# Rebuilding an eight-core transformer layer: interleaved query slices, resident K/V weights, token-major outputs and softmax sums off TensorE

## The edit

The kernel is rewritten. (1) A core owns 32 of the 128 tokens of every block; the key order inside a block is rotated so that its own 32 come first, and causality needs only four masked pieces per group of four blocks. (2) The K and V weights are loaded once into 128 KB per partition; one block is prepared while the last is projected; keys are made for four blocks at a time, values directly token-major. (3) The transposed own tokens are copied by GpSimd, stored and read back, so queries need no second preparation; their matmuls are placed between attention steps. (4) A score tile is up to 1,024 wide (two key blocks); VectorE adds the exps in f32, GpSimd splits the sum into two bf16 halves, two ones-matmuls per unit sum over partitions, and ScalarE inverts by Ln and Exp; masks are applied by GpSimd. (5) Dense and down use the activations as the stationary operand and give token-major results; their norms run behind the last two output chunks.

Lines marked ... are left out of the diff.

```diff
-    wtape = nc.dram_tensor("wtape", [NSLAB, 128, IC, 128], F32, kind="ExternalInput").ap()
-    wsl = sb("wsl", [128, 3, IC2, 128], BF16, _st_off + 512)
-    QDR = nc.dram_tensor("QDR", [KVH, G, 128, TPC], BF16).ap()
...
+UNITS = [(kv, g) for kv in range(KVH) for g in range(NG - 1, -1, -1)]
+TILES = [(u, kv, g, t) for u, (kv, g) in enumerate(UNITS) for t in range(2 + 2 * g)]
+NT = len(TILES)
...
+def fill_until(n):
+    kv, r = n // NTK, n % NTK + 1
+    if kv < KVH - 1:
+        return 4 * IC + kv * 8 * IC + min(8 * IC, (8 * IC * r) // (NTK - 3))
+    t4 = 50
+    return 4 * IC + kv * 8 * IC + min(4 * IC, (4 * IC * r + t4 - 1) // t4)
...
+    wv = sb("wv", [128, 2, IC, 512], BF16, 0)
+    wk = sb("wk", [128, KVH, IC, 128], BF16, 64 * KB)
...
+        def turn_x(b, q):
+            if q == 0:
+                t.wait_ge(s_nm, b + 1)
+            turn(4 * b + q, xn[b % 2][:, q // 2, 1024 * (q % 2):1024 * (q % 2 + 1)])
+
+        def value_part(b, h, turning):
+            e = ev_v(b, h)
+            t.wait_ge(s_te, 4 * (b + 1))
+            if e >= 4:
+                t.wait_ge(s_ev, e - 3)
             for i in range(IC):
+                if b == 0 and i % 4 == 0:
+                    t.wait_ge(s_wv[8 * h + i // 4], 16)
+                if turning is not None and i % 8 == 0:
+                    turn_x(turning, i // 8)
+                mm = t.matmul(pp[:, e % 4, :], xnt[:, xslot(b), i, :], wv[:, h, i, :],
                               start=(i == 0), stop=(i == IC - 1))
+            mm.then_inc(s_acc, 1)
+
+        def key_part(g, h, turning):
+            e = ev_k(g, h)
+            s0 = 0 if g % 2 == 0 else 1
+            t.wait_ge(s_ev, e - 3)
+            if g == 0:
+                t.wait_ge(s_wk[h], 16)
+            for i in range(IC):
+                if turning is not None and i % 8 == 0:
+                    turn_x(turning, i // 8)
+                mm = t.matmul(pp[:, e % 4, :], wk[:, h, i, :], xnt[:, s0:s0 + 4, i, :],
+                              start=(i == 0), stop=(i == IC - 1))
+            mm.then_inc(s_acc, 1)
+
+        t.wait_ge(s_const, 32)
...
+        for g in range(NG):
+            if g == 0:
+                for k in range(4):
+                    value_part(k, 0, k + 1 if k < 3 else None)
+                for k in range(4):
+                    value_part(k, 1, None)
+            else:
+                for k in range(4):
+                    b = 4 * g + k
+                    value_part(b, 0, b + 1 if k < 3 else None)
+                    value_part(b, 1, None)
+            for h in range(KVH):
+                key_part(g, h, 4 * g + 4 if (g < NG - 1 and h == (4 if g == 0 else 1)) else None)
...
+            mm = t.matmul(pp[:, bank, :], wq[:, h, i, :],
+                          xto[:, 16 * half:16 * half + 16, 32 * i:32 * (i + 1)],
+                          start=(i == 0), stop=(i == IC - 1))
...
+                t.matmul(pp[:, b0, :], key(ka), qs, start=True, stop=True, skip_group_check=True)
+                mm = t.matmul(pp[:, b0 + 1, :], key(kb), qs, start=True, stop=True, skip_group_check=True)
...
+        def total(u):
+            t.wait_ge(s_hl, 2 * u + 2)
+            if u == 0:
+                t.wait_ge(s_qev, 4)
+            else:
+                t.wait_ge(s_lnr, u)
+            t.matmul(pp[:, 6, :], onesb, shi, start=True, stop=False)
+            t.matmul(pp[:, 6, :], onesb, slo, start=False, stop=True).then_inc(s_sum, 1)
...
+        for n in range(NT):
+            if n + 1 < NT:
+                scores(n + 1)
+            for x in range(done, fill_until(n)):
+                query_matmul(x)
+            done = fill_until(n)
+            weigh(n)
...
+        def dense_matmul(c, pos, i, bank):
+            n = 8 * c + i // 4
+            blk = NPOS - 1 - pos
+            return t.matmul(pp[:, bank, :], attn[:, i, 128 * blk:128 * (blk + 1)],
+                            ring[:, n % 16, i % 4, :], start=(i == 0), stop=(i == IC - 1), skip_group_check=True)
...
+                    if pos >= 2 and c == 6 and i % 8 == 4:
+                        if pos == 2 and i == 4:
+                            t.wait_ge(s_de, 48)
+                        turn_y(pos - 2, i // 8)
+                    mm = dense_matmul(c, pos, i, aa % 6)
...
+        def invert(u):
+            s.wait_ge(s_sum, u + 1)
+            if u >= 1:
+                s.wait_ge(s_att, u)
+            s.activation(rec, pp[:, 6, :], AF.Ln).then_inc(s_lnr, 1)
+            s.wait_ge(s_lnr, u + 1)
+            s.activation(rec, rec, AF.Exp, scale=-1.0).then_inc(s_rec, 1)
...
+            src = pp[:, 2 * (n % 2):2 * (n % 2) + 2, :].rearrange("p b c -> p (b c)")
+            s.activation(pex[:, n % 3, 0:w], src[:, 0:w], AF.Exp,
                          bias=bsb[:, SHIFT_COL:SHIFT_COL + 1]).then_inc(s_exp, 1)
...
+                v.tensor_tensor(ac[:, :, :], ac[:, :, :], ex[:, :].rearrange("p (a c) -> p a c", a=2),
+                                ALU.add).then_inc(s_add, 1)
...
+            v.tensor_tensor(dst, pp[:, (a + 2) % 8, :], bias, ALU.add).then_inc(s_oe, 1)
+            v.wait_ge(s_oe, a + 1)
+            return v.bn_stats(sty[:, pos, 6 * c:6 * c + 6], dst)
...
+        for h in range(2):
+            for c in range(8):
+                g.dma_start(wv[:, h, 4 * c:4 * c + 4, :], wvd[h, c]).then_inc(s_wv[8 * h + c], 16)
+        for h in range(KVH):
+            g.dma_start(wk[:, h, :, :], wkd[h]).then_inc(s_wk[h], 16)
+        for b in range(NBLK):
+            g.wait_ge(s_te, 4 * (b + 1))
...
+            g.tensor_copy(ownst, xnt[:, xslot(b), :, 0:32]).then_inc(s_own, 1)
...
+        def split(u):
+            g.wait_ge(s_add, ADD_AFTER[last_tile(u)])
+            if u >= 1:
+                g.wait_ge(s_sum, u)
+            g.tensor_copy(shi, acc[:, u % 2, 0, :]).then_inc(s_hl, 1)
+            g.wait_ge(s_hl, 2 * u + 1)
+            g.tensor_tensor(slo, acc[:, u % 2, 0, :], shi, ALU.subtract).then_inc(s_hl, 1)
...
+        for u in range(len(UNITS)):
+            n = TILE0[u]
+            g.wait_ge(s_exp, n + 1)
+            g.tensor_tensor(pex[:, n % 3, 0:128], pex[:, n % 3, 0:128], mask2[:, 0:128],
+                            ALU.mult).then_inc(s_msk, 1)
...
+            g.tensor_tensor(pex[:, n % 3, 384:640], pex[:, n % 3, 384:640], mask2,
+                            ALU.mult).then_inc(s_msk, 1)
+            if u >= 1:
+                split(u - 1)
...
+                    for hf in (1, 0):
+                        sy.dma_start(xto[:, 16 * hf:16 * hf + 16, :],
+                                     XNO[16 * hf:16 * hf + 16].rearrange("b p f -> p b f")).then_inc(s_xt[hf], 16)
...
+        order = [(s + k) % 4 for k in range(4)]
+        xbc = np.ascontiguousarray(xr[:, order].reshape(NBLK, 128, D))
+        xoc = np.ascontiguousarray(xr[:, s].reshape(NPOS, 128, D))
+        actual = np.concatenate([np.arange(32) + 32 * o for o in order])
+        keep = (actual[:, None] <= 32 * s + np.arange(32)[None, :]).astype(np.float32)
...
```

More of the change, by code:

```diff
@@ L8 @@
 from concourse.bass_utils import run_bass_kernel_spmd
+from contextlib import ExitStack
 F32 = mybir.dt.float32
 BF16 = mybir.dt.bfloat16
-U8 = mybir.dt.uint8
 AF = mybir.ActivationFunctionType
@@ new lines, with last_tile @@
+D = 4096
+IC = 32
+NBLK = 32
+NG = 8
+KVH = 8
+G = 4
+MC = 32
+NPOS = 8
+QSCALE = float(1.0 / np.sqrt(128.0))
+EXP_SHIFT = -25.0
+EPS_COL = 2 * MC
+SHIFT_COL = 2 * MC + 1
+NBC = 2 * MC + 2
+KB = 1024
+UNITS = [(kv, g) for kv in range(KVH) for g in range(NG - 1, -1, -1)]
+TILES = [(u, kv, g, t) for u, (kv, g) in enumerate(UNITS) for t in range(2 + 2 * g)]
+NT = len(TILES)
+TILE0 = [0]
+for _kv, _g in UNITS:
+    TILE0.append(TILE0[-1] + 2 + 2 * _g)
+NTK = TILE0[NG]
+def last_tile(u):
+    return TILE0[u + 1] - 1
@@ new lines, in tile_of, with early_copy, count_early, adds_of_tile_done @@
+def tile_of(kv, g, t):
+    return TILE0[kv * NG + (NG - 1 - g)] + t
+def early_copy(u):
+    return UNITS[u][1] in (1, 2)
+def count_early(u):
+    return sum(1 for v in range(u + 1) if early_copy(v))
+ADD_AFTER = []
+_c = 0
+for _u, _kv, _g, _t in TILES:
+    _c += 3 if _t == 1 else 1
+    ADD_AFTER.append(_c + (1 if (_g >= 1 and _t == 1 + 2 * _g) else 0))
+    _c = ADD_AFTER[-1]
+def adds_of_tile_done(n):
+    u, kv, g, t = TILES[n]
+    return ADD_AFTER[n] - (1 if (g >= 1 and t == 1 + 2 * g) else 0)
@@ new lines, with xslot @@
+NQ = 8 * KVH
+def fill_until(n):
[4 more added lines that the diff above has]
+    return 4 * IC + kv * 8 * IC + min(4 * IC, (4 * IC * r + t4 - 1) // t4)
+Q_DONE_AT = {}
+for _n in range(NT):
+    _lo = fill_until(_n - 1) if _n else 4 * IC
+    for _k in range(_lo // IC, fill_until(_n) // IC):
+        Q_DONE_AT.setdefault(_n, []).append(_k)
+def xslot(b):
+    g, k = b // 4, b % 4
+    return 4 if (g % 2 == 1 and k == 0) else k
@@ new lines, in slot_before, with kpos, ev_v, ev_k @@
+def slot_before(b):
+    for p in range(b - 1, -1, -1):
+        if xslot(p) == xslot(b):
+            return p
+    return -1
+def kpos(kb):
+    g, k = kb // 4, kb % 4
```

(281 more changed lines are left out.)

1048 lines of the change are left out of this document (495 added, 553 removed).

## The computation

```python
x = x + _layernorm(attn(_layernorm(x)))                  # x: 2 x 4096 x 4096, f32
x = x + _layernorm(ffn(_layernorm(x)))
# attn: qkv = q @ w_qkv.T  (32 query heads, 8 key/value heads, head size 128)
scores = jnp.einsum('bskgd,btkd->bkgst', qh, kh) * scale
scores = jnp.where(causal, scores, jnp.finfo(scores.dtype).min)
probs = jax.nn.softmax(scores, axis=-1)
attn = jnp.einsum('bkgst,btkd->bskgd', probs, vh)
return attn @ w_dense.T
# ffn, all of width 4096
x12 = jnp.einsum('bsk,mk->bsm', x, w12) + b12
x1, x2 = jnp.split(x12, 2, axis=-1)
x4 = jax.nn.silu(x1) * x2
return jnp.einsum('bsm,nm->bsn', x4, w3) + b3
```

## Where the time went without the edit

| | |
|---|---|
| time, two runs | 5714.06 and 5363.68 us (median 5538.87) |
| profiled execution | 5362.69 us, span 5361.1 us |
| granted TensorE clock of the cores | 0.912 to 0.913 |
| PE busy | 4178.1 us (78%), 20096 matmuls |
| DVE / ACT / POOL busy | 1186.7 / 972.7 / 242.6 us |

### Its profile

One profiled execution on the slowest core, in us unless ns is written; L12 is line 12 of the kernel. 1 busy time (PEld: TensorE's weight loads), 2 busy tenths in 40 slices (PEclk: granted clock), 3 DMA queues, 4 the chain that ended last, 5 costly groups with the idle time before them and its releaser, 6 DMA issues.

```text
span 5361.1 us, 53710 instructions; the slowest of 8 cores (5350.6 to 5361.1 us)
## 1 busy us (share of the span) xinstructions
PE 4178.1 (78%) x20096; PEld 1902.3 (35%) x20096; DVE 1186.7 (22%) x1552; ACT 972.7 (18%) x1603; POOL 242.6 (5%) x463
## 2 busy tenths in 40 slices
PE   1882972973964999788888888881599999988881
PEld 1431432432432444333333333331244444433330
DVE  5005005015014000244343300007300000011116
ACT  0000000000000000678888800000000000000000
POOL 0000000000000000000000000000000000000000
PEclk9995995995986999999999999995799999999996
DMA  4443442543542555322222133334344444433335
GB/s 126 83 82 130 80 93 110 90 99 104 89 106 93 95 97 94 91 65 65 61 70 72 35 55 64 64 58 92 77 76 75 79 77 74 78 63 63 63 63 192
DMA packets 204502, 448.19 MB, mean 84 GB/s; under 512 B 79280, under 2 KB 136624, under 8 KB 194016
## 3 DMA queue, kind: packets, MB, share of 16 engines
q0 software_dynamic: 65760, 243.41, 27.9%
q1 hardware_dynamic: 132736, 117.46, 7.2%
q10 hardware_dynamic: 5760, 83.89, 4.3%
HBM read 637.65 MB, written 50.33 MB: 128 GB/s over the span
## 4 chain that ended last, share of the span: by engine, by line
PE 66%; DVE 13%; ACT 11%; issue 6%; DMA 3%; ACTq 0%; DVEq 0%; SPq 0%; POOL 0%; POOLq 0%
PE pp L193 57%; ACT psl L370 9%; DVE stats L394 6%; PE pt L202 5%; DVE xnscr L407 2%; DVE xnT L403 2%; PE pp L272 2%; PE pp L248 1%; DMA xscr<-xb 1%; PE pp L274 1%; DVE psl L443 1%; DMA wsl<-wtape 1%; DVE ydst L491 1%; ACT ydst L378 1%; ACT vstage L352 1%
## 5 line engine op out<-in xcount | busy, mean ns | idle before, releaser
L193 PE MATMUL pp<-xnT,wsl 128*128 128x512 bf16 x6144 | 1347.1, 381 | 6.4 <-DMA wsl<-wtape 5.0
L193 PE MATMUL pp<-xn2T,wsl 128*128 128x512 bf16 x4096 | 886.5, 380 | 2.3 <-DMA wsl<-wtape 2.2
L193 PEld LDWEIGHTS pp<-xnT,wsl 128*128 128x128 bf16 x6144 | 598.8, 98 | 725.8 <-issue 23.4
L370 ACT ACTIVATE psl<-pp,bsb 128x512 bf16<-128x512 f32 x1152 | 740.3, 687 | 182.0 <-PE pp L248 177.8
L202 PE MATMUL pt<-idsb,xnscr 128*128 128x128 bf16 x1280 | 161.9, 307 | 561.9 <-DVE xnscr L407 448.6
L193 PEld LDWEIGHTS pp<-xn2T,wsl 128*128 128x128 bf16 x4096 | 400.8, 98 | 487.6 <-issue 6.5
L272 PE MATMUL pp<-psl,vsl 128*128 128x512 bf16 x1152 | 443.4, 385 | 105.6 <-DVE psl L443 73.2
L193 PE MATMUL pp<-attn,wsl 128*128 128x512 bf16 x2048 | 454.1, 380 | 4.6 <-DVE attn L450 4.6
L513 POOL DMA_DIRECT2D wsl<-wtape x448 | 236.5, 528 | 4820.9 <-PE pp L193 4778.9
L193 PE MATMUL pp<-x,wsl 128*128 128x512 bf16 x2048 | 452.4, 379 | 1.2 <-DVE x L483 1.2
L274 PE MATMUL pp<-psl,onesb 128*128 128x512 bf16 x1152 | 443.5, 385 | 0.0
(11 more groups left out here) (37 smaller groups left out, 1199.8 us busy)
## 6 DMA issues: line engine op xcount, KB each, us to landing
wsl<-wtape POOLq DMA_DIRECT2D x448, 512.0 KB, 5.4
xscr<-xb ACTq DMA_DIRECT2D x32, 2048.0 KB, 8.4
msl<-mtab SPq DMA_DIRECT2D x64, 512.0 KB, 4.1
xscr<-xown ACTq DMA_DIRECT2D x8, 2048.0 KB, 8.0
yout<-ostage SPq DMA_DIRECT2D x8, 2048.0 KB, 7.8
KDR<-kstage SPq DMA_DIRECT2D x64, 128.0 KB, 3.4
VDR<-vtstage SPq DMA_DIRECT2D x64, 128.0 KB, 4.2
QDR<-qstage SPq DMA_DIRECT2D x64, 128.0 KB, 4.1
```

The lines of the kernel that those rows point to most:

```text
L193: mm = t.matmul(pp[:, bank, 0:width], wsl[:, n % 3, i % IC2, :], rhs(i), start=(i == 0), stop=(i == IC - 1))
L370: s.activation(psl[:, i % 3, :], pp[:, SB[i % 3], :], AF.Exp, bias=bsb[:, SHIFT_COL:SHIFT_COL + 1]).then_inc(s_exp, 1)
```

## A guess before measuring

TensorE was taken as the bound wherever it isn't waiting for a layer norm: 3,580 us of matmuls, about 125 of transposes, and waits of 130 (start), 100 (attention), 50 (norms, tail), plus 20 for masked matmuls, gave about 4,010 us, from 3,880 to 4,200.

## On the chip

The edit saved 26.6% of the run time.

The new kernel takes 3,939.8 us (median of all 11 runs; seven of them lie between 3,937.8 and 3,941.2 us). The kernel before takes 5,363.7 to 5,366.4 us; the ratio is 0.734, with a 95% interval of 0.733 to 0.735. Between the two profiled spans, 5,361.1 and 3,937.2 us, the difference is 1,424 us.

A forecast was written before the change was run, and what follows sets the result against it.

The forecast's parts named there:

- the start: First K/V group: 32 MB of weights and 10 MB of tokens land in 170 us against 56 us of matmuls; some 130 us lost.
- the transposes: Whole kernel: transposes fall from 2,304 to 1,280, at no more than 0.126 us each, adding about 125 us.
- Fewer matmuls: Attention: from 3 x 1152 to 2 x 1056 plus 128 for the sums, 1,216 matmuls or 263 us fewer.
- TensorE stays the bound of attention: Attention: a tile with query filling keeps TensorE about 1.65 us, ScalarE's exp about 1.2 us; short units and last head excepted.
- 16,576 matmuls at 0.216: Whole kernel: all remaining work counted in 512-column matmuls, at 0.216 us each, takes 3,580 us.
- attention: waits and small matmuls: Attention: about 100 us of waits in short units and the last head; small masked matmuls, 20 us.
- norms after dense, tail: After dense and at the kernel's end: norms and tail mostly hidden, about 50 us left.
- The feared way to the other side: Attention: GpSimd and VectorE delay each other, 576 tiles each wait about 3 us more, ending near 5,740 us; slower at 0.02.

## Afterwards

### Why the prediction was right

The forecast was 4,010 us (3,880 to 4,200), faster; measured were 3,939.8 us, 0.734 of the time before. The mechanism was right: TensorE bounds the kernel, and what was won is mostly its waiting. Two terms of the sum, the start and the transposes, were each more than 50 us too large.

**The main cause is that TensorE no longer stands still.** Its idle time fell from 1,183 to 231 us, which is 952 of the 1,424 us won; its busy time fell from 4,178 to 3,707 us, of which 263 are the 1,216 matmuls fewer in attention at 0.216 us each. The largest piece is the K/V stage: 1,567 us before, 1,017 after, with the same 4,096 projection matmuls. Before, each block's norm and transposes stood ahead of the projections; now a block is prepared while the one before it is projected. With preparation put back in bursts of four blocks, the new kernel took 4,161.8 us, 222 more; with a single transpose bank besides, 4,254.0 us. That is 314 us by experiment, against 551 us that the stage gained. The rest is read from the trace only: waits and work of the value transposes, 64.8 + 24.6 = 89 us, which token-major values don't need, and longer waits for the norms, 361.8 us for the 32 blocks against 181.4 us with bursts and one bank. In the kernel before, a burst's first load was issued only as the projections ended: at 400.5 us in one case, with the first transpose at 422.1. These two were not tried alone.

The other 496 us of lost idle time lie in the other stages and are read from the trace only as well. Dense is the clearest: its 236 us of idle time before were waits for the norms after it (148.7 us), for evictions ahead of transposes (64.8) and for copies out of the transpose bank (22.7); now 27 us are left. No run put these back.

**It was not the weight traffic.** The prediction priced the resident K/V weights only by their late landing at the start. With the K weights loaded again for every group of four blocks, 112 MB more per core, the new kernel took 3,955.9 us, 16 more.

**Fewer matmuls: right in count and nearly in worth.** The forecast took 1,216 matmuls out of attention and gave each 0.216 us. Putting the sums back on TensorE added 928 and cost 173 us, 0.19 us each. In an unbroken stream 128 query matmuls took 27.64 us, 215.9 ns each. The Trainium skill, "TensorE: Matmul & The Clock Gate", section "Back-to-back issue gap", gives N / 2.4 + 2.5 ns at the upper clock for an isolated matmul, 215.8 ns for 512 columns, and about 131 ns for a sustained stream of weight loads and matmuls. The stream here ran at the first value and not at the second, and the measurement decides.

**TensorE stays the bound of attention: right, on a condition that the forecast used and did not stress.** It reckoned a tile with its query matmuls, 1.65 us, against ScalarE's 1.2 us. It named VectorE only as a danger. An add of 1,024 values into the f32 sum takes 1.225 us, more than an exp of the same width (1.112 us) and more than the 0.86 us of a bare tile's four matmuls; what hides it is the three or four query matmuls in each tile. With the same query matmuls in two bursts per K/V head, the kernel took 4,245 us. With the sums on TensorE as well it took 4,262: then moving the sums to VectorE is worth only some 18 us, and 173 us with the queries between. The two changes carry each other. The Trainium skill's "VectorE: DVE Perf Modes", section "The perf-mode tier table (the rule you actually need)", has tensor_tensor in f32 at its slowest rate, 2,293 ns for 2,048 elements. Half of that, an estimate, is 1,147 ns. The trace has 1,225: an instruction's time is not all proportional to its width, as an f32 add of 512 columns takes 0.723 us and not half of 1.225.

**The terms of the sum.** All come from the new kernel's trace:

| term | forecast, us | measured, us |
|---|---|---|
| 16,576 matmuls at 0.216 | 3,580 | 3,580 |
| transposes | 125 | 70 |
| start | 130 | 76 |
| attention: waits and small matmuls | 120 | 136 |
| norms after dense, tail | 50 | 75 |

- *Start, one of the two largest misses.* A steady group of four blocks takes 117.65 us; 1,016.7 less 8 of them leaves 76. The forecast set 170 us of loading against 56 us of matmuls in the first group. That count was half of the true one: a group has 4,096 / 8 = 512 projection matmuls, 111 us. With 111 us its own sum gives some 75 us lost. That this would have met the 76 is partly luck, as its rate of 250 GB/s, from the landing time of single transfers, was low too: with many in flight, 14.55 MB of converted weights (29.1 MB as read) and 11.66 MB of other traffic moved in the first 130 us, 313 GB/s. TensorE waited 0.3 us for weights there, but 51.5 us for normalised tokens and 11.9 us for evictions; a megabyte of tokens took 18.9 us to land in that stretch, and 8.3 us between 200 and 1,000 us.
- *Transposes.* They were priced with the 0.126 us of stretches in which TensorE ran at the lower clock. In the new kernel they stand between other matmuls, at the upper clock: a group's 128 cost 117.65 - 512 x 0.216 = 7.1 us, 0.055 us each. The 70 us take that price for all 1,280.
- *Attention.* The total was near by luck: waits for GpSimd's masks cost 36 us and not most of 100, but the wait for a query's eviction before the next one can use the same bank, 59.4 us, was not in the sum.
- *Norms and tail.* The norms after dense still cost about 41 us. After the last matmul 34 us pass; one wait in them, 4.35 us, is for a quarter of the residual that has to be read back before it is added.

The feared way to the other side, GpSimd and VectorE holding up each tile by 3 us, did not come about: TensorE waited 36 us for masks in all, over 64 units.

### What to carry over

Find the stretches in which the bound engine is idle and ask what stands ahead of it. Preparing one block ahead of its use was worth 222 us here, and 314 us with a second transpose bank; the 1,216 matmuls taken out of attention are 263 us at 0.216 us each. Independent matmuls put between dependent steps pay twice: they hide ScalarE and VectorE, and they make it worthwhile to move sums to a VectorE that would otherwise be the slower one. Judge such changes together, as one alone may show little: the moved sums were worth 18 us without the queries between and 173 us with them.

### What the runs showed of the hardware

Short waits can cost clock. In the run with the sums on TensorE and the queries in bursts, two waits of 0.5 and 1.6 us for masks are followed by matmuls spaced 0.43 us, the pace of the lower clock, 1.2 GHz, before the spacing is 0.22 us again (start us, us, engine, line, tile):

```profile
1501.62 0.38 PE L376 MATMUL pp<-pex,vsl 128*128 128x512 bf16 x1 [0.47 <-POOL pex L870]
...
1503.99 0.32 PE L379 MATMUL pp<-pex,cst 128*128 128x384 bf16 x1 [1.56 <-POOL pex L876]
...
1505.42 0.64 PE L356 MATMUL pp<-q,ksl 128*128 128x512 bf16 x1
1505.85 0.63 PE L391 MATMUL pp<-pex,cst 128*128 128x512 bf16 x1
...
1508.27 0.38 PE L392 MATMUL pp<-pex,cst 128*128 128x512 bf16 x1
1508.48 0.38 PE L395 MATMUL pp<-pex,vsl 128*128 128x512 bf16 x1
```

Not every such wait does. On the same core 14 us later, waits of 0.25 and 1.56 us are followed by the full pace:

```profile
1517.98 0.32 PE L379 MATMUL pp<-pex,cst 128*128 128x384 bf16 x1 [1.56 <-POOL pex L876]
...
1518.63 0.38 PE L355 MATMUL pp<-q,ksl 128*128 128x512 bf16 x1
1518.84 0.38 PE L356 MATMUL pp<-q,ksl 128*128 128x512 bf16 x1
```

What decides between the two is not shown here. With the sums on TensorE and the queries between the tiles, waits of 0.47 and 1.71 us left the spacing at 0.22 us as well.

In the K/V stage the clock is a part of the gain, of a size that was not measured by itself: the granted clock was 0.86 before and 0.99 after, and 0.88 with preparation in bursts.
